# Dense transposed probabilities, a norm that ends in PSUM, a mask laid by TensorE and a root taken by GpSimd in a twelve-layer attention kernel

**Profiler page.** The page is one execution under the profiler, slowest core; times in us unless marked ns, Lnnn a source line. Parts: engine busy times, 40 slices in busy tenths (PEclk is TensorE's granted clock), DMA queues, the critical chain, the costliest instruction groups (busy, mean ns, idle before and its releaser), DMA issues. The chain is left out here.

```text
span 1078.0 us, 31522 instructions; the slowest of 8 cores (1073.2 to 1078.0 us)
## 1 busy us (share of the span) xinstructions
PE 890.5 (83%) x11947; PEld 659.4 (61%) x11947; DVE 868.6 (81%) x1568; ACT 745.2 (69%) x1865; POOL 635.2 (59%) x544
## 2 busy tenths in 40 slices
PE   6868888988888988988779776788788888888875
PEld 2347776776767767767644222466666666666664
DVE  3588999999999999999524996588888888887853
ACT  3237887887887887878726542467777777777773
POOL 0557677577577576676410772567666675765530
PEclk9798999998998999999989999799999999999997
DMA  5523332432433333333210000324343333423220
GB/s 159 152 60 70 90 81 65 119 88 70 111 89 87 95 92 101 82 86 101 75 59 1 1 0 0 82 72 115 80 112 85 95 96 78 119 48 85 63 52 8
DMA packets 62492, 84.19 MB, mean 78 GB/s; under 512 B 14724, under 2 KB 33672, under 8 KB 62216
## 3 DMA queue, kind: packets, MB, share of 16 engines
q1 hardware_dynamic: 62344, 82.19, 29.7%
HBM read 37.90 MB, written 0.20 MB: 35 GB/s over the span
## 5 line engine op out<-in xcount | busy, mean ns | idle before, releaser
L1015 POOL TENSOR_TENSOR qk_rows<-rot_products 128x512 f32<-128x512 f32 x168 | 214.8, 1279 | 104.5 <-DVE rot_products L831 103.6
L831 DVE TENSOR_TENSOR rot_products<-psum,rot_scaled 128x1024 f32<-128x1024 f32 x168 | 203.4, 1211 | 13.8 <-ACT squares L679 9.9
L1023 POOL TENSOR_TENSOR qk_rows<-qk_rows,rnorm 128x512 f32<-128x512 f32 x168 | 182.7, 1116 | 52.4 <-DVE rnorm L865 52.4
L449 PE MATMUL psum<-wqkv_hi,xs_hi 128*128 128x512 f32 x252 | 120.1, 477 | 30.4 <-DVE rot_products L831 25.2
L679 ACT ACTIVATE squares<-psum 128x512 f32<-128x512 f32 x168 | 98.1, 594 | 52.8 <-PE psum L453 51.7
L838 DVE TENSOR_REDUCE sumsq<-squares 128x8 f32<-128x512 f32 x168 | 113.5, 676 | 0.0
L482 PE MATMUL psum<-ident,qk_rows 128*128 128x128 f32 x672 | 102.4, 285 | 9.3 <-POOL qk_rows L1023 9.0
L712 ACT ACTIVATE probs<-psum,minus_row_max 128x64 f32<-128x64 f32 x336 | 100.5, 327 | 6.5 <-DVE minus_row_max L871 5.0
L1004 POOL TENSOR_TENSOR probs<-probs,rden 128x512 f32<-128x512 f32 x84 | 89.0, 1068 | 24.7 <-DVE rden L890 24.7
L574 PE MATMUL psum<-mlp_normed,w 128*128 128x128 f32 (+1 forms) x252 | 43.0, 314 | 73.0 <-DVE mlp_normed L914 73.0
L453 PE MATMUL psum<-wqkv_hi,xs_lo 128*128 128x512 f32 x252 | 102.5, 407 | 0.4 <-POOL xs_lo L997 0.3
(11 more groups left out here) (161 smaller groups left out, 2047.7 us busy)
## 6 DMA issues: line engine op xcount, KB each, us to landing
v_pairs<-v_rows SPq DMA_DIRECT2D x672, 64.0 KB, 2.0
wqkv_staged<-in_Wqkv SPq DMA_DIRECT2D x36, 512.0 KB, 4.6
wo<-in_Wo SPq DMA_DIRECT2D x12, 512.0 KB, 6.7
w<-in_W SPq DMA_DIRECT2D x12, 341.0 KB, 7.0
qk_scale<-in_qk_scale SPq DMA_DIRECT2D x12, 128.0 KB, 3.9
w<-in_W SPq DMA_DIRECT2D x12, 128.0 KB
mb_bc_pick<-in_mb_bc_pick SPq DMA_DIRECT2D x1, 1024.0 KB, 6.1
gla_v_w<-in_gla_v_w SPq DMA_DIRECT2D x1, 512.0 KB, 6.6
```

The source lines that it names most:

```text
L449: PE.matmul(bank_c, xh, hi, start=True, stop=False)
L831: V.tensor_tensor(m["mm"][:, c % 2, :, :].rearrange("p a (h e) -> p a h e", e=DH), ps, cos_sin, ALU.mult)\
L1015: G.tensor_tensor(m["qk"][:, s % 2, c * CH:(c + 1) * CH].rearrange(half, a=2, e=DH // 2), cos, sin[:, :, ::-1, :], ALU.add).then_inc(S["ad ...
L1023: G.tensor_tensor(part, part, m["rn"][:, s % 2, HC * c:HC * c + HC].unsqueeze(2).to_broadcast([P, HC, DH]), ALU.mult).then_inc(S["rot_done ...
```

**Timings so far.**

- median of 3 runs: 1077.77 us (1076.97 to 1078.13)
- profiled execution's span, slowest core: 1078.0 us (cores: 1073.2 to 1078.0)
- mean granted TensorE clock of its cores: 0.942 to 0.959
- busy: TensorE, VectorE: 890.5 us (83%), 868.6 us (81%)
- busy: ScalarE, GpSimd: 745.2 us (69%), 635.2 us (59%)
- two successive centrings (line 563) in the second stack: start at 859.89 and 881.17 us
- value products, 64 recorded matmuls of a step of the first stack: 2.09 us
- mask fill of ScalarE (line 704), one: 1.02 us

**Computes.**

```python
def l2norm(t):
    return t / jnp.maximum(jnp.linalg.norm(t, axis=-1, keepdims=True), 1e-12)

def attn_layer(x, Wqkv, qs, ksc, Wo):          # 16 heads of 64, windows of 32 tokens
    q, k, v = jnp.split(x @ Wqkv, 3, -1)
    q = l2norm(q) * qs
    k = l2norm(k) * ksc
    q = q * cos * scale + rotate_half(q) * sin * scale
    k = k * cos * inv + rotate_half(k) * sin * inv
    out = local_attention(q, k, v)             # own and previous window, masked, softmax
    return out @ Wo

def ffn_layer(x, g, bln, W1, b1, W2, b2):
    mu = x.mean(-1, keepdims=True)
    var = ((x - mu) ** 2).mean(-1, keepdims=True)
    xn = (x - mu) / jnp.sqrt(var + 1e-05) * g + bln
    a, gate = jnp.split(xn @ W1 + b1, 2, -1)
    return a * jax.nn.gelu(gate, approximate=False) @ W2 + b2

for i in range(DEPTH):                          # DEPTH = 6
    x = attn_layer(shift_tokens(x), ...) + x
    x = ffn_layer(shift_tokens(x), ...) + x
```

**Patch.**

- Transposed probabilities lose the axis that kept a zeroed block beside each head's half. Each PSUM bank of them is copied by one ScalarE operation over all 128 partitions; the VectorE copies and the memset of the buffer are gone. A value product now takes the 64 rows of one head as contraction and 32 columns: 64 products a step where there were 32. The two heads of a pair go to different output banks, and both banks are signalled by the last products.
- The centred MLP input is no longer copied to SBUF by ScalarE. VectorE reads it from PSUM, writes the scaled one to PSUM, and adds the bias from there.
- The mask is laid into the score banks by two bf16 matmuls with an identity, in each step; ScalarE's fill is gone, and so are two groups of three filler matmuls in the second stack's list.
- VectorE only floors the sum of squares; GpSimd raises it to the power -0.5.

```diff
         def probs_block(g):
-            rows = slice(64 * par, 64 * par + 64)
-            return (m["pt"][rows, 4 * g:4 * g + 4, :, par, :]..., tr_ps[g][rows, :]...)
+            return m["pt"][:, 4 * g:4 * g + 4, :, :].rearrange("p h w i -> p (h w) i"), tr_ps[g]
...
+        def pe_mask(s):
+            for par in range(2):
+                wait(PE, S["exp1_done" if par else "sub_done"], s)
+                PE.matmul(s_ps[par], ident_b[:, :], mask_of(s), start=True, stop=False, skip_group_check=True)
...
         def pe_pv(s, q):
             for w in range(WPT):
                 for j in range(2):
-                    hp, at = 2 * q + j, 2 * P * (q % 2) + 2 * WIN * w
-                    last = PE.matmul(o_ps[q // 2][DH * j:DH * j + DH, at:at + 2 * WIN],
-                                     m["vp"][:, s % VP_SLOTS, w, DH * hp:DH * hp + DH],
-                                     m["pt"][:, hp, w, :, :].rearrange("p a i -> p (a i)"), start=True, stop=True)
-            if q % 2:
-                last.then_inc(S["o_mm"], 1)
+                    hp, at = 2 * q + j, P * q + WIN * w
+                    for par in range(2):
+                        rows = slice(64 * par, 64 * par + 64)
+                        last = PE.matmul(o_ps[par][DH * j:DH * j + DH, at:at + WIN],
+                                         m["vp"][rows, s % VP_SLOTS, w, DH * hp:DH * hp + DH],
+                                         m["pt"][rows, hp, w, :], start=True, stop=True)
+                        if (q, w, j) == (HP // 2 - 1, WPT - 1, 1):
+                            last.then_inc(S["o_mm"], 1)
...
# pe_stack: first stack, then second stack
+                    on(step, pe_mask)
                     on(step, pe_scores, 0)
...
+                    on(step - 1, pe_mask)
                     on(step - 1, pe_scores, 0)
...
-                    on(step, pe_between, qk_bank)
...
-                    on(step - 1, pe_between, probs_bank)
...
         def act_center(s):
             A.activation(ln_sq[:, :], center_ps, ACT.Square).then_inc(S["xc_ev"], 1)
-            A.activation(ln_xc[:, :], center_ps, ACT.Copy).then_inc(S["xc_ev"], 1)
...
# act_stack, both stacks
-                    on(step, act_mask)
...
-        def dve_rnorm(s):            # nine operations
+        def dve_floor(s):
+            V.wait_ge(S["red_done"], QKC * s + QKC)
+            wait(V, S["rnorm"], s - 1)
+            V.tensor_scalar(m["hs"][:, s % 2, :], m["ss"][:, :], 1e-24, None, ALU.max).then_inc(S["ss_floor"], 1)
...
         def dve_xn(s):
-            V.scalar_tensor_tensor(xn[:, :], ln_xc[:, :], vec[:, par, 0:1], ln_rstd[:, :], ALU.mult, ALU.mult)\
+            V.scalar_tensor_tensor(var_ps, center_ps, vec[:, par, 0:1], ln_rstd[:, :], ALU.mult, ALU.mult)\
                 .then_inc(S["xn1"], 1)
             V.wait_ge(S["xn1"], s + 1)
-            V.tensor_scalar(xn[:, :], xn[:, :], vec[:, par, 1:2], None, ALU.add).then_inc(S["xn2"], 1)
+            V.tensor_scalar(xn[:, :], var_ps, vec[:, par, 1:2], None, ALU.add).then_inc(S["xn2"], 1)
...
# dve_stack, both stacks
-                    on(step - 1, dve_probs_t, 0)
-                    on(step - 1, dve_probs_t, 1)
...
+        def pool_rnorm(s):           # ahead of pool_scale(.., 0) in both stacks
+            G.wait_ge(S["ss_floor"], s + 1)
+            wait(G, S["rot_done"], QKC * (s - 1))
+            G.tensor_tensor(m["rn"][:, s % 2, :], m["hs"][:, s % 2, :], minus_half[:, :].to_broadcast([P, 2 * HEADS]),
+                            ALU.pow).then_inc(S["rnorm"], 1)
```

More of the change, by code:

```diff
@@ L54 @@
 PAIRS = 16 * 4 * WPT
[L55 to L58, removed]
+NORM_OPS = 5
 MASKED = -1e30
@@ L98, in stream_needed @@
     return stream_after(s - LAYER_TILES[layer - 1])
-def mask_fills(s):
-    return s - stack_of(s)
 def third_at(s):
@@ L135, in build @@
         mean = sb("mean", [P, P])
-        masks = sb("masks", [P, 2, 2 * WIN])
+        masks = sb("masks", [P, 2, 2 * WIN], BF16)
+        ident_b = sb("ident_bf16", [P, P], BF16)
+        minus_half = sb("minus_half", [P, 1])
         pick = sb("pick", [P, 2])
@@ L139, in build @@
         norm_cols = sb("norm_cols", [P, 3, TILES])
-        CONSTS = ((mean, "mean"), (ident, "ident"), (masks, "masks"), (pick, "pick"))
+        CONSTS = ((mean, "mean"), (ident, "ident"), (masks, "masks"), (ident_b, "ident_bf16"), (pick, "pick"))
         wh = sb("wqkv_hi", [P, 2, 3 * INNER], F32R)
@@ L151, in build @@
         rots = sb("rot_scaled", [P, 2, 4 * DH])
-        ot = sb("o_t", [P, HP // 2, WPT, 2, WIN])
-        ln_xc = sb("mlp_centered", [P, P])
+        ot = sb("o_t", [P, 2, HP // 2, P])
         ln_sq = sb("mlp_squares", [P, P])
@@ L169, in build @@
         mb["wout"] = sb("mb_out_w", [P, 2, D])
-        probs_t = sb("probs_t", [P, HP, WPT, 2, WIN])
+        probs_t = sb("probs_t", [P, HP, WPT, WIN])
         busy = sb("busy", [P, CH], BF16)
@@ L187, in build @@
         m["ss"] = fsb("sumsq", [P, 2 * HEADS])
-        m["ny"] = fsb("newton_y", [P, 2 * HEADS])
-        m["nt"] = fsb("newton_t", [P, 2 * HEADS])
-        m["hs"] = fsb("minus_sumsq", [P, 2 * HEADS])
+        m["hs"] = fsb("sumsq_floored", [P, 2, 2 * HEADS])
         m["rn"] = fsb("rnorm", [P, 2, 2 * HEADS])
@@ L258, in build @@
             "xs_hi", "xs_lo", "whi_done", "wconv", "qkv_mm", "sq_done", "m_done", "red_done",
-            "rsq", "add_done", "rot_done", "v_ev", "pn_done", "oT_ev", "qkT_mm",
-            "qkT_ev", "s_mm", "max_done", "sub_done", "mask", "den_sum", "exp1_done", "exp0_done", "den_done", "pT_mm", "pT_ev", "pT_odd",
+            "ss_floor", "rnorm", "add_done", "rot_done", "v_ev", "pn_done", "oT_ev", "qkT_mm",
+            "qkT_ev", "s_mm", "max_done", "sub_done", "den_sum", "exp1_done", "exp0_done", "den_done", "pT_mm", "pT_ev",
             "o_mm", "rots_done", "wo_mm", "mid_done",
@@ L459, in qk_bank @@
             else:
-                for copied in ("pT_ev", "pT_odd"):
-                    wait(PE, S[copied], 2 * (s - 2) + g + 1)
+                wait(PE, S["pT_ev"], 2 * (s - 2) + g + 1)
             return tr_ps[g % 2]
@@ L468, in probs_bank @@
             else:
-                for copied in ("pT_ev", "pT_odd"):
-                    PE.wait_ge(S[copied], 2 * (s - 1) + g + 1)
+                PE.wait_ge(S["pT_ev"], 2 * (s - 1) + g + 1)
             return tr_ps[g]
-        def pe_between(s, bank_of):
-            pe_busy(3, bank_of(s, 0))
         def pe_qk_t(s, g):
@@ L484, in pe_qk_t, with probs_block @@
             last.then_inc(S["qkT_mm"], 1)
-        def probs_block(g, par):
-            rows = slice(64 * par, 64 * par + 64)
-            return (m["pt"][rows, 4 * g:4 * g + 4, :, par, :].rearrange("p h w i -> p (h w) i"),
-                    tr_ps[g][rows, :].rearrange("p (x i) -> p x i", i=WIN))
+        def probs_block(g):
+            return m["pt"][:, 4 * g:4 * g + 4, :, :].rearrange("p h w i -> p (h w i)"), tr_ps[g]
         def pe_probs_t(s, g):
@@ L499, in pe_probs_t, with mask_of @@
             last.then_inc(S["pT_mm"], 1)
[L501 to L506, removed]
+        def mask_of(s):
+            return masks[:, 1 if STEPS[s][1] == 0 else 0, :].unsqueeze(1).to_broadcast([P, HP, 2 * WIN])
+        def pe_mask(s):
+            for par in range(2):
+                wait(PE, S["exp1_done" if par else "sub_done"], s)
+                PE.matmul(s_ps[par], ident_b[:, :], mask_of(s), start=True, stop=False, skip_group_check=True)
         def pe_scores(s, half):
@@ L512, in pe_scores @@
                 PE.wait_ge(S["qkT_ev"], 4 * s + 4)
[L513 to L518, removed]
             for hp in range(4 * half, 4 * half + 4):
@@ L537, in pe_pv @@
                 PE.wait_ge(S["pT_ev"], 2 * s + 2)
-                PE.wait_ge(S["pT_odd"], 2 * s + 2)
                 if s > STACKS[stack_of(s)][0]:
@@ L555, in pe_wo @@
             for i in range(4 * g, 4 * g + 4):
-                last = PE.matmul(wo_ps, wo[:, layer % 2, i, :], ot[:, i // 2, :, i % 2, :], start=(i == 0), stop=(i == HP - 1))
+                last = PE.matmul(wo_ps, wo[:, layer % 2, i, :], ot[:, i // 4, i % 4, :], start=(i == 0), stop=(i == HP - 1))
             if g == 1:
@@ L565, in pe_var @@
         def pe_var(s):
-            PE.wait_ge(S["xc_ev"], 2 * s + 2)
+            PE.wait_ge(S["xc_ev"], s + 1)
             PE.matmul(var_ps, mean[:, :], ln_sq[:, :], start=True, stop=True).then_inc(S["var_mm"], 1)
@@ L696, in act_qk_t @@
             A.activation(out, tr_ps[g % 2].rearrange("p (i q) -> p i q", i=4), ACT.Copy).then_inc(S["qkT_ev"], 1)
[L698 to L705, removed]
         def act_exp_odd(s):
@@ L722, in act_probs_t @@
             wait(A, S["o_mm"], 2 * s)
-            A.activation(*probs_block(g, 0), ACT.Copy).then_inc(S["pT_ev"], 1)
+            A.activation(*probs_block(g), ACT.Copy).then_inc(S["pT_ev"], 1)
         def act_out_t(s, g):
@@ L727, in act_out_t @@
             wait(A, S["wo_mm"], s)
```

(34 more changed lines are left out.)

**Forecast.** VectorE was taken to bound the first stack, no engine the second, where a step is a dependent chain. 1077.8 less 41 and 14 us gave 1023, set at 1028 us for waits elsewhere; range 1004 to 1058.

**After the run.** Run time went up by 14.9%.

The changed kernel takes 1241.22 us (median of 4 runs, 1235.36 to 1243.76) against 1077.95 us before; the ratio is 1.1495 (95% interval 1.1458 to 1.1531). It is 163 us slower, or 3.9 us for each of the 42 steps.

The account below looks back on a forecast made before the run.

Parts of the forecast that it names:

- the price of the power: Root of the sums, both stacks: GpSimd's power on 32 elements, guessed at 0.5 us, replaces a 2 us chain.
- The way to the other side: Power takes some 4 us a call, delaying scaling and transposes 2 us in 42 steps; near 1095 us; slower 0.08.
- The first stack's gain of 1.7 us a step: First stack: TensorE regains chiefly its 1.8 us normed-input wait and part of rotation waits, less the mask; 24 steps, 41 us.
- The second stack's gain of 0.8 us a step: Second stack: shorter normed-input wait and a dropped copy, less later output banks; net 0.8 us, 18 steps, 14 us.
- the dropped copy: Second stack, ScalarE's copy that the change removes: 0.3 us a step gained.
- the late output banks: Second stack: both banks end with the last value product, ScalarE's first copy precedes the fourth square; about 0.8 us later.
- The first term: Second stack: the norm change gives back at most 1.6 us a step of TensorE's wait for the normed input.
- The narrow value products: Value products on TensorE: 64 small ones for 32, half as wide, taken as no longer.
- The sum: VectorE's savings a step: copies 1.4, small root operations 2.1, norm operations 1.3, together 4.8 us; not all can come back.

**Why the prediction was wrong.**

The prediction was 1028 us with a range of 1004 to 1058, a gain. Measured were 1241 us against 1078 before, a loss of 163 us. The main cause is the power on GpSimd: it takes 5.43 us a call, and with a multiplication in its place, and nothing else altered, the same kernel took 1049 us.

**The failed step: the price of the power.** The prediction put GpSimd's power on 32 columns at a guessed 0.5 us, in place of a 2 us chain of VectorE. It took 5.43 us. No row of the kernel before has a power, and the multiplications of GpSimd, 1.1 us for 512 columns, say nothing of one: the same call with a multiplication took 0.24 us. With VectorE's nine root operations alone put back the changed kernel took 1056.8 us (1080.6 before, same chip), and the power alone in the kernel before made it 1256.1. The power is paid at 0.158 us a column (1.65 us for 8 columns, 5.43 us for 32). The Trainium skill, GPSIMD Engine Reference, section 3.1 (Elementwise, side-by-side cycle accounting), gives about 2.6 cycles an element for GpSimd's elementwise work; at the 1.2 GHz that the section uses this is about 1.1 us for 512 columns, an estimate. The scalings, multiplications of 512 columns, took 1.04 us, near to it; the power, at 0.158 us a column, is some 70 times over it.

**How slower was described, and mis-sized.** The way to the other side was named rightly: a long power holds up scalings and transposes. It was priced with 4 us a call and 2 us a step, ending at 1095, with 8% for all of slower. Against the kernel with the root put back the power costs 4.0 us a step in the first stack and 4.3 in the second (medians of the eight cores: 17.36 to 21.36 us, and 21.06 to 25.33). In the first stack GpSimd's list has it behind the split of the new stream, so all of its 5.42 us lie between the split and the first scaling, where GpSimd had waited 0.58 us for VectorE's root. TensorE waits 3.2 us a step on average for the scaled rows (135.7 us in all), the output projection behind the transposes waits with them, and in 22 of the 42 steps the first four transposes then take 1.04 to 1.09 us, where four take 0.6 us at full clock. The granted clock read behind four of these waits is 0.50, and behind one of those with 0.63 us it is 1.00.

**The first stack's gain of 1.7 us a step** was right, once the power is out of the way. VectorE was relieved by 4.8 us a step, as counted (18.1 us busy before, 13.3 in the changed kernel). With a multiplication in the power's place a step went from 19.00 to 17.29 us, 1.7 us less, and with the root put back to 17.36. TensorE is then the full engine, as forecast: busy about 92% of the stretch from 60 to 560 us. Its wait for the normed input fell from 1.8 to 0.4 us a time (with the root put back), and the norm's two operations from 1.05 and 0.96 to 0.36 and 0.35 us. That the number fits so closely is in part luck: mask and norm alone, with the root and both copies still on VectorE, already gave 1.5 us.

**The second stack's gain of 0.8 us a step** wasn't there: 20.81 us before, 20.93 with the multiplication and 21.06 with the root put back. The prediction took up to 1.6 us from the wait for the normed input and 0.3 from the dropped copy, and 0.8 off for the late output banks. The value part costs 0.85 us a step there (20.21 us with it put back too), near to that 0.8, but the pauses described below have a share in it. The first term was too high: that wait fell only from 1.6 to 1.0 us, and mask and norm together gave 0.6 us a step. With the multiplication the second stack is 0.9 us a step off the forecast (0.1 lost, where 0.8 was to be gained). Over 18 steps that is 17 of the 21 us between the predicted 1028 and the measured 1049 us of that kernel, which lies inside the predicted range.

**The narrow value products**, taken as no longer. Their busy time bears that out, 2.07 us for 2.09, yet the group now has pauses in it: once 106 of the 128 recorded products ran, and the other 22 came after 5.15 us in which the program awaits no semaphore. In the trace such pauses end 1.2 to 1.6 us after a packet of instructions has landed. The prediction had no term for them. Mask and norm alone made the kernel 4.2% faster (1037.2 us), the value part alone 2.3% slower (1112.6 us).

**What VectorE's nine operations are worth.** The sum counted 2.1 us a step of them among VectorE's savings, and said that not all savings come back. Taken from VectorE, with a 0.24 us multiplication and a handoff to GpSimd in their place, they gave 7.6 us in 42 steps (1056.8 to 1049.2): VectorE was busy 72% of the time by then, and TensorE 85%.

**What to carry to other kernels.**

An operation that no row of the trace prices is the term to bound first, above all one that replaces a chain of known length on the path: nine operations of 0.2 us were cheap beside one of 5.4. An engine that is busy 59% of the time, as GpSimd was, isn't a free place for work if its list is what the others wait for. Cutting products into twice as many of half the width left their busy time as it was and still brought pauses between them. And when two results go to two banks, see which product signals each: a later signal moves the reader, and all that stands behind the reader in its list.

**What the runs showed of the hardware.**

- GpSimd's tensor-tensor power in f32 took 5.43 us for 32 columns on 128 partitions and 1.65 us for 8; the multiplication of 32 took 0.24 us.
- In one step of the changed kernel TensorE ran no matmul from 307.5 to 311.0 us; its granted clock was 0.50 from 311.0 to 314.0 us and 0.96 from 314.0 to 318.0 us.
- A VectorE operation of 128x128 with f32 operands took 1051 ns from and to SBUF and 0.36 us from and to PSUM, in the same place of the program. What made the first one longer wasn't tried.
- With 128 recorded value products in a group, TensorE paused within it with no semaphore to wait for, up to 5.15 us at a time:

```profile
222.42 1.81 PE L530 MATMUL psum<-probs_t,v_pairs 64*64 64x32 f32 x106
229.38 0.86 PE L530 MATMUL psum<-probs_t,v_pairs 64*64 64x32 f32 x22 [5.15 <-issue]
```

  This is the first stack of the changed kernel with the root put back. Its TensorE pauses of this kind sum to 26.3 us ahead of value products, and to 1.5 us in the kernel before. The instruction queue moved 117 packets of 16 KB there and 97 before; it moved 96 with the value part put back too, and 118 with the value part alone. The Trainium skill, Runtime: NRT & Kernel Launch, Instruction fetch mechanics, says that an engine's instructions come in blocks of 256 and that crossing a block is mostly hidden. By its figure the 2656 more matmuls and as many loads are about 21 blocks, an estimate, near the 20 packets more that the profile counts. The crossing isn't hidden here. In this trace TensorE has 20 pauses of 0.5 us or more named issue, 16 of them ahead of a value product, and each ended 1.2 to 1.6 us after a packet of the instruction queue had landed; the packets start 6.8 us apart in the median, and a moment taken at random lies so behind a landing in one case of twenty. The packet of the pause above started at 227.0 and landed at 227.9 us, and the matmuls went on at 229.4. In the changed kernel it is 23 of 24 pauses; the kernel before has only two, and they fit as well. So the pauses are waits for late instructions as far as the times of a trace can show; no run took the cause away.
